# A two-layer adapter network on one core: which queue issues each of the first loads, and in which order

## The chip, the cores and the metric

The kernel runs on one core of a Trainium2 chip. The metric is the device time of one execution in microseconds, the median over several runs. An engine is called by its name in the profile: PE is TensorE (PEld its weight load), ACT is ScalarE, DVE is VectorE, POOL is GpSimd, SP is SyncE. SPq and ACTq are the instructions that SP and ACT spend on starting transfers.

## The reference

The input `x` is 32 sequences of 32 tokens with 512 features in float32, 1024 tokens in all. There are two layers, each made of a conditioning part and a mixture part; `itok_*` hold one adapter number per sequence.

```python
# layer 0, per token n of sequence b
Bx  = einsum('bni,bri->bnr', x, B[ids0])          # c0B, 8 adapters of rank 16
c   = einsum('bnr,bor->bno', Bx, A[ids0])         # c0A
h   = einsum('nd,erd->ner', c, A) * top2_softmax(c @ W_router.T)   # f0A, f0Wr
x   = x + c @ W_base.T + b_base + 2 * einsum('ner,eor->no', h, B)  # f0W, f0b, f0B
# layer 1: a base matrix (c1W) with gated adapters (c1A, c1B, c1Wr, a bias of 5 for ids1),
# then four gated adapters (f1A, f1B, f1Wr), and again x + the result
```

## The kernel before, in words

Everything is held in SBUF at once: `x` as 8 tiles of 128 tokens (tiles 0 to 3 are the first half), and each weight in one buffer. The weights are multiplied together on the chip first (`M1` = f0W by c0A and so on), so that the tokens see short products only. Nearly all operands have to be transposed on PE (`transposes`, L768, the matmul at L773), then copied out of PSUM by ACT in a rounded form `_hi`, and DVE makes the rest `_lo` (L498); a product in full precision is three passes, hi·hi (L783), hi·lo (L787) and lo·hi (L791).

Nothing plans the work: each engine has one list of instructions written out by hand, and semaphores tie the lists together. A load has its own semaphore `ld[...]`, which goes up by 16 as it lands. The queues before the change are these.

- SP (L278 to L297) starts, in this order, c0B, x2, x3, the two small loads of `ids_i` (L281, L282), f0W (1 MB in one), c0A, f0A, five loads into `rows_sb`, the second half of x (1 MB), c1W (1 MB), f0B, c1A, c1B, f1B. Then it stores the result tile by tile.
- ACT starts x0 and x1 (L337, L338), then loads its function table and takes up its copies: c0BT_hi (L397), the four x tiles (L359) and their full copies (L365), f0W chunk 0 (L369), c0A_hi (L404, which waits for c0A itself), f0W chunks 1 to 3, H_hi, f0A and the rest.
- POOL makes constants (L309 to L323), the last an affine select (L322), and then waits for c0A, f0B, c1B and f1B in turn to put each in another order (L327).
- DVE makes c0BT_lo, then waits for both ids (L696), copies them into ids_f (L698), and only then makes the four xTs_lo; later c0A_lo and the f0W_lo.
- PE (L928 to L1023) warms up (L819), then does c0B, x0, x1, x2, x3, `spread_ids` (L825, which needs ids_f), `h0` on tiles 0 and 1 and on tiles 2 and 3 (each L783, L787, L791), f0W, f0A, the two transposes of `rows_sb`, the product M1 (L783 to L791 with c0A), the narrow product (L961), and after that the second half of x, c1W, and everything that belongs to the tokens.

f0W, c0B, x, f0A and c1W are read in runs of 2 KB or more; c0A, f0B and c1B are read in runs of 256 bytes (`four_rows`), 1024 runs for each.

Of the kernel before, what the change touches and what calls it, by code (L numbers as in the profile page):

```python
# [5 lines left out]
P = 128  # L6
# [18 lines left out]
def adaln_ffn_two_layers(nc, x, ids0, ids1, c0A, c0B, f0W, f0b, f0Wr, f0A, f0B, c1W, c1Wr, c1A, c1B, f1A, f1B, f1Wr, out):  # L25
# [29 lines left out]
    TPB = 2  # L55
    BPT = P // S
# [16 lines left out]
    with ExitStack() as ctx:  # L73
        def sb(name, shape, dt=F32):
            return ctx.enter_context(nc.sbuf_tensor(name, shape, dt))
# [23 lines left out]
        ids_i = sb("ids_i", [BPT, NB + TILES], I32)  # L99
# [67 lines left out]
        ld = {k: sem("ld_" + k) for k in ("c0B", "x0", "x1", "x2", "x3", "xh1", "c0A", "f0W", "f0A", "rows", "ids",  # L167
                                          "f0B", "c1W", "c1A", "c1B", "f1B")}
# [107 lines left out]
        @block.sync  # L276
        def _(sp):
            sp.dma_start(c0B_sb[:, :], er_rows(c0B)).then_inc(ld["c0B"], 16)  # L278
            sp.dma_start(x_sb[:, 2, :], x_tok[:, 2, :]).then_inc(ld["x2"], 16)
            sp.dma_start(x_sb[:, 3, :], x_tok[:, 3, :]).then_inc(ld["x3"], 16)  # L280
            sp.dma_start(ids_i[:, 0:NB], ids0.rearrange("(a b) -> a b", a=1).to_broadcast([BPT, NB])).then_inc(ld["ids"], 16)  # L281
            sp.dma_start(ids_i[:, NB:NB + TILES], ids1.rearrange("(i q) -> q i", q=BPT),  # L282
                         allow_slow_non_contiguous=True).then_inc(ld["ids"], 16)
            sp.dma_start(f0W_sb[:, :, :], f0W.rearrange("(k p) d -> p k d", p=P)).then_inc(ld["f0W"], 16)
            sp.dma_start(c0A_sb[:, :, :, :].rearrange("p e j r -> p e (j r)"), four_rows(c0A)).then_inc(ld["c0A"], 16)
            sp.dma_start(f0A_sb[:, :], er_rows(f0A)).then_inc(ld["f0A"], 16)
            sp.dma_start(rows_sb[0:ER4, :], er_rows(f1A)).then_inc(ld["rows"], 16)
            sp.dma_start(rows_sb[ER4:NPP, :], f1Wr).then_inc(ld["rows"], 16)
            sp.dma_start(rows_sb[F0WR_AT:F0WR_AT + E, :], f0Wr).then_inc(ld["rows"], 16)
            sp.dma_start(rows_sb[C1WR_AT:C1WR_AT + E, :], c1Wr).then_inc(ld["rows"], 16)  # L290
            sp.dma_start(rows_sb[B_AT:NR, 0:P], f0b.rearrange("(c p) -> c p", p=P)).then_inc(ld["rows"], 16)
            sp.dma_start(x_sb[:, HALF:TILES, :], x_tok[:, HALF:TILES, :]).then_inc(ld["xh1"], 16)
            sp.dma_start(c1W_sb[:, :, :], c1W.rearrange("(p j) d -> p j d", j=C)).then_inc(ld["c1W"], 16)
            sp.dma_start(f0B_sb[:, :, :, :].rearrange("p e j r -> p e (j r)"), four_rows(f0B)).then_inc(ld["f0B"], 16)
            sp.dma_start(c1A_sb[:, :], er_rows(c1A)).then_inc(ld["c1A"], 16)
            sp.dma_start(c1B_sb[:, :, :, :].rearrange("p e j r -> p e (j r)"), four_rows(c1B)).then_inc(ld["c1B"], 16)
            sp.dma_start(f1B_sb[:, :, :, :].rearrange("p e j r -> p e (j r)"), four_rows(f1B)).then_inc(ld["f1B"], 16)  # L297

            for i in range(TILES - 1):
                sp.wait_ge(y_out, acted(i))  # L300
                sp.dma_start(out_tok[:, i, :], out_sb[:, i, :]).then_inc(stored, 16)
            sp.wait_ge(tile7_left_out, 1)
            sp.dma_start(out_tok[:, 7, 0:D // 2], out_sb[:, 7, 0:D // 2]).then_inc(stored, 16)
            sp.wait_ge(stored, 16 * (TILES + 1))

        @block.gpsimd
        def _(pool):

            nc.gpsimd.memset(ident[:, :], 0.0).then_inc(pool_step, 1)  # L309
            pool.wait_ge(pool_step, 1)  # L310
            nc.gpsimd.affine_select(out=ident[:, :], in_=ident[:, :], compare_op=ALU.not_equal, fill=1.0, base=0,
                                    pattern=[[-1, P]], channel_multiplier=1).then_inc(consts_made, 1)
            nc.gpsimd.memset(batch_row[:, :, :], 0.0).then_inc(pool_step, 1)
            pool.wait_ge(pool_step, 2)
            nc.gpsimd.affine_select(out=batch_row[:, :, :], in_=batch_row[:, :, :], compare_op=ALU.not_equal, fill=1.0,
                                    base=0, pattern=[[-1, BPT], [0, S]], channel_multiplier=1).then_inc(batch_row_made, 1)
            nc.gpsimd.iota(part_i[:, :], pattern=[[0, 1]], base=0, channel_multiplier=1).then_inc(consts_made, 1)
            nc.gpsimd.iota(expert_i[:, :], pattern=[[1, E]], base=0, channel_multiplier=0).then_inc(consts_made, 1)

            nc.gpsimd.memset(at_least[:, :, :], 0.0).then_inc(pool_step, 1)  # L320
            pool.wait_ge(pool_step, 3)
            nc.gpsimd.affine_select(out=at_least[:, :, :], in_=at_least[:, :, :], compare_op=ALU.is_gt, fill=LEAST,  # L322
                                    base=0, pattern=[[1, E], [-1, E]], channel_multiplier=0).then_inc(consts_made, 1)  # L323

            def repack(k, src, dst):
                pool.wait_ge(ld[k], 16)
                nc.gpsimd.tensor_copy(dst, src[:, :, :, :].rearrange("p e j r -> p j e r")).then_inc(repacked, 1)  # L327

            repack("c0A", c0A_sb, c0A_er[:, :, :, :])
            repack("f0B", f0B_sb, f0B_er[:, :, :, :])  # L330
            repack("c1B", c1B_sb, c1B_er[:, :, :, :])
            for h in range(TPB):
                repack("f1B", f1B_sb, f1B_er[:, :, h, :, :])

        @block.scalar
        def _(act):
            act.dma_start(x_sb[:, 0, :], x_tok[:, 0, :]).then_inc(ld["x0"], 16)  # L337
            act.dma_start(x_sb[:, 1, :], x_tok[:, 1, :]).then_inc(ld["x1"], 16)  # L338

            exps_done = [0]  # L340

# [409 lines left out]
        def _(pe):  # L751
# [179 lines left out]
            pe.wait_ge(ld["c0B"], 16)  # L931
            done("c0B", transposes(fill("c0B"), C, lambda c: c0B_sb[:, c * P:(c + 1) * P]))
            for i in range(HALF):
                pe.wait_ge(ld[f"x{i}"], 16)
                x_tile(i)
            spread_ids()
            h0(0, range(0, TPB))
            h0(0, range(TPB, HALF))
            pe.wait_ge(ld["f0W"], 16)
            for j in range(C):  # L940
                f0W_T(j)
            pe.wait_ge(ld["f0A"], 16)
# [3 lines left out]
            b = fill("rows")  # L946
# [104 lines left out]
```

## Time and profile before

| what | us |
|---|---|
| median of 3 runs | 69.87 (69.74 to 70.28) |
| the profiled execution, its own time | 70.26 |
| its span, first to last instruction | 68.5 |
| PE busy | 63.3 (92%) |
| DVE busy | 41.8 (61%) |
| ACT busy | 29.9 (44%) |
| POOL busy | 4.3 (6%) |
| bytes moved | 8.25 MB, of which 6.07 MB read |

The profiled execution took 1.76 us more than its span, which lies outside the instructions. A busy share is a mean over the whole span. The granted clock of PE is full (1.00, its level of 2.4 GHz) in every slice of the page.

### The profile page before, as it was taken

The numbers are of one execution on the slowest core, as the hardware profiler recorded it, in microseconds if no ns is written. First come the engines' busy times: TensorE is split into PE (matmuls) and PEld (weight loads), VectorE is DVE, ScalarE is ACT, GpSimd is POOL, SyncE is SP. The second block draws the span as 40 slices with busy tenths as digits, with TensorE's granted clock in tenths as the row PEclk, the third lists the DMA queues.
The fourth block names the chain that finished last, engine by engine and source line by source line (L and its number), as shares of the span: only waits on it lengthen the run. The fifth ranks groups of instructions, "written<-read, shape, count | busy, mean of one in ns | idle before, by whom it ended". The sixth has DMA issues, their size and how long they took to land.

```text
span 68.5 us, 1175 instructions
## 1 busy us (share of the span) xinstructions
PE 63.3 (92%) x406; PEld 56.3 (82%) x406; DVE 41.8 (61%) x176; ACT 29.9 (44%) x65; POOL 4.3 (6%) x17
## 2 busy tenths in 40 slices
PE   3996999899999999999999999999999999999900
PEld 3985999698999998798789999878998896867800
DVE  4205974991469950474779924899588849586120
ACT  0706994990589518678001006103010223759620
POOL 4500000300004600000000000000000000000000
PEclk9999999999999999999999999999999999999999
DMA  0998999999993000000000000000000000164982
GB/s 0 291 365 234 346 333 272 282 415 412 290 259 59 0 0 0 0 0 10 5 0 0 0 0 5 0 0 0 0 0 0 0 10 0 77 230 159 339 327 99
DMA packets 7330, 8.25 MB, mean 120 GB/s; under 512 B 4036, under 2 KB 4296, under 8 KB 7196
## 3 DMA queue, kind: packets, MB, share of 16 engines
q1 hardware_dynamic: 6892, 7.52, 35.0%
q10 hardware_dynamic: 432, 0.66, 2.7%
q8 instruction: 3, 0.05, 0.3%
q14 instruction: 3, 0.02, 0.1%
HBM read 6.07 MB, written 2.10 MB: 119 GB/s over the span
## 4 chain that ended last, share of the span: by engine, by line
PE 76%; DMA 13%; SPq 4%; issue 1%; ACT 1%
PE c L873 16%; DMA f0A_sb<-in_L_ffn_A_dram 13%; PE t L773 8%; PE w L783 5%; PE w L787 5%; PE w L791 5%; PE w L975 5%; PE c L899 3%; PE c L836 3%; PE c L883 3%; PE c L791 3%; PE c L787 3%; PE c L783 3%; PE c L773 3%; PE w L899 3%; PE c L961 1%
## 5 line engine op out<-in xcount | busy, mean ns | idle before, releaser
L873 PE MATMUL c<-Q,xT 128*128 128x204 f32 x64 | 11.9, 337 | 0.0
L873 PEld LDWEIGHTS c<-Q,xT 128*128 128x128 f32 x64 | 10.9, 190 | 0.1
L346 ACT ACTIVATE expd<-shifted 128x32 f32<-128x32 f32 (+2 forms) x8 | 1.8, 222 | 11.6 <-DVE shifted L626 8.7
L646 DVE SCALAR_TENSOR_TENSOR gated<-picked,inv,c 128x128 f32<-128x128 f32 x16 | 4.6, 344 | 0.1
L819 PE MATMUL w<-gatedT 128*128 128x128 f32 x12 | 2.9, 434 | 1.1 <-DVE gatedT L687 1.1
L659 DVE SCALAR_TENSOR_TENSOR xT<-c,bcol,xT 128x512 f32<-128x512 f32 x4 | 2.9, 748 | 1.5 <-PE c L791 1.5
L378 ACT CAST gatedT_hi<-t 128x512 fp32r<-128x512 f32 x2 | 1.2, 586 | 5.9 <-PE t L773 5.9
L975 PE MATMUL w<-ppT,c1W_sb 128*128 128x68 f32 x32 | 3.7, 273 | 0.0
L390 ACT COPY gatedT<-t 128x256 f32<-128x256 f32 (+1 forms) x3 | 1.3, 444 | 5.4 <-PE t L773 5.4
L659 DVE SCALAR_TENSOR_TENSOR xT<-w,bcol,xT 128x512 f32<-128x512 f32 x4 | 3.0, 749 | 1.1 <-PE w L791 1.1
L975 PEld LDWEIGHTS w<-ppT,c1W_sb 128*128 128x128 f32 x32 | 3.7, 192 | 0.0
L819 PEld LDWEIGHTS w<-gatedT 128*128 128x128 f32 x12 | 2.6, 330 | 1.1 <-DVE gatedT L687 1.1
L498 DVE TENSOR_TENSOR xTs_lo<-t,xTs_hi 128x512 fp32r<-128x512 f32 x4 | 2.6, 681 | 0.7 <-ACT xTs_hi L359 0.7
L498 DVE TENSOR_TENSOR gatedT_lo<-t,gatedT_hi 128x512 fp32r<-128x512 f32 x2 | 1.4, 692 | 2.5 <-ACT gatedT_hi L378 2.5
L394 ACT COPY x_sb<-w 128x512 f32<-128x512 f32 x4 | 2.4, 588 | 1.1 <-PE w L925 0.5
L498 DVE TENSOR_TENSOR f0WT_lo<-c,f0WT_hi 128x512 fp32r<-128x512 f32 x4 | 2.6, 684 | 0.4 <-ACT f0WT_hi L369 0.4
L498 DVE TENSOR_TENSOR xTs_lo<-c,xTs_hi 128x512 fp32r<-128x512 f32 x4 | 2.6, 683 | 0.1
L498 DVE TENSOR_TENSOR c0BT_lo<-t,c0BT_hi 128x512 fp32r<-128x512 f32 x1 | 0.7, 690 | 3.2 <-ACT c0BT_hi L397 3.2
L773 PE MATMUL c<-ident,x_sb 128*128 128x128 f32 x16 | 2.1, 276 | 0.5 <-DMA x_sb<-in_x_dram 0.5
L773 PE MATMUL t<-ident,gated 128*128 128x128 f32 x16 | 2.6, 276 | 0.0
L365 ACT COPY xT<-c 128x512 f32<-128x512 f32 x4 | 2.3, 612 | 0.7 <-DVE xTs_lo L498 0.7
L365 ACT COPY xT<-t 128x512 f32<-128x512 f32 x4 | 2.5, 616 | 0.3 <-DVE xTs_lo L498 0.3
(177 smaller groups left out, 152.8 us busy)
## 6 DMA issues: line engine op xcount, KB each, us to landing
out_dram<-x_sb SPq DMA_DIRECT2D x7, 256.0 KB, 2.5
f0W_sb<-in_L_ffn_W_base_dram SPq DMA_DIRECT2D x1, 1024.0 KB, 7.6
x_sb<-in_x_dram SPq DMA_DIRECT2D x1, 1024.0 KB, 8.3
c1W_sb<-in_L_cond_W_dram SPq DMA_DIRECT2D x1, 1024.0 KB, 11.3
x_sb<-in_x_dram ACTq DMA_DIRECT2D x2, 256.0 KB, 4.1
x_sb<-in_x_dram SPq DMA_DIRECT2D x2, 256.0 KB, 4.5
c0B_sb<-in_L_cond_B_dram SPq DMA_DIRECT2D x1, 256.0 KB, 3.1
c0A_sb<-in_L_cond_A_dram SPq DMA_DIRECT2D x1, 256.0 KB, 8.6
```

The costliest lines, as they stand in the source:

```text
L365: nc.scalar.copy(xT[:, :, i * P:(i + 1) * P], cols(t, P)).then_inc(xT_ready, 1)
L498: return nc.vector.tensor_tensor(lo, full, hi.bitcast(F32), ALU.subtract).then_inc(lo_ready, 1)
L646: last = nc.vector.scalar_tensor_tensor(out=gated[:, tiles[k], :].rearrange("p (e r) -> p e r", r=R), in0=pk[:, k, :].unsqueeze(2).to_broa ...
L659: nc.vector.scalar_tensor_tensor(out=xT[:, j, s], in0=x1T_bank(h, j)[:, :], scalar=bcol[:, j:j + 1], in1=xT[:, j, s], op0=ALU.add, op1=ALU ...
L773: last = nc.tensor.transpose(dst[0:m, c * k:(c + 1) * k], s, ident[0:k, 0:k])
L783: nc.tensor.matmul(dst, a[c][0], b[c][0], start=start and c == 0, stop=False, skip_group_check=True)
L787: nc.tensor.matmul(dst, a[c][1], b[c][0], start=False, stop=False, skip_group_check=True)
L791: last = nc.tensor.matmul(dst, a[c][0], b[c][1], start=False, stop=stop and c == n - 1, skip_group_check=True)
L819: nc.tensor.matmul(wide[1][:, 0:P], gatedT1[:, 0:P], gatedT1[:, 0:P], start=True, stop=True)
L873: last = nc.tensor.matmul(cbank[i // TPB][:, o:o + NQ], xT[:, c, i * P:(i + 1) * P], Q[:, c, :], start=(c == 0 and i % TPB == 0), stop=(c ...
L899: nc.tensor.matmul(b[:, at:at + P], xT[:, c, i * P:(i + 1) * P], ident[:, :], is_transpose=True, start=(at == 0), stop=False, skip_group_c ...
L975: last = nc.tensor.matmul(wide[1][:, c * NPP:(c + 1) * NPP], c1W_sb[:, j, c * P:(c + 1) * P], ppT[:, j, :], start=(j == 0), stop=(j == C - ...
```

## The change

Only the loads change: the engine that starts each, and the order in each engine's list. Every computing instruction is as it was.

- SP starts c0B, x1, the left half of x3's columns, the first two of f0W's four blocks of rows, f0A, then the five loads into rows_sb, the second half of x, c1W and the rest as before.
- ACT starts x0, x2, the right half of x3, the last two blocks of f0W, and c0A, all ahead of its table load.
- POOL starts both ids behind its last affine select.
- PE waits for 32 in place of 16 at x3 and f0W, since each is now two loads.

```diff
         @block.sync
             sp.dma_start(c0B_sb[:, :], er_rows(c0B)).then_inc(ld["c0B"], 16)
-            sp.dma_start(x_sb[:, 2, :], x_tok[:, 2, :]).then_inc(ld["x2"], 16)
-            sp.dma_start(x_sb[:, 3, :], x_tok[:, 3, :]).then_inc(ld["x3"], 16)
-            sp.dma_start(ids_i[:, 0:NB], ids0.rearrange("(a b) -> a b", a=1).to_broadcast([BPT, NB])).then_inc(ld["ids"], 16)
-            sp.dma_start(ids_i[:, NB:NB + TILES], ids1.rearrange("(i q) -> q i", q=BPT),
-                         allow_slow_non_contiguous=True).then_inc(ld["ids"], 16)
-            sp.dma_start(f0W_sb[:, :, :], f0W.rearrange("(k p) d -> p k d", p=P)).then_inc(ld["f0W"], 16)
-            sp.dma_start(c0A_sb[:, :, :, :].rearrange("p e j r -> p e (j r)"), four_rows(c0A)).then_inc(ld["c0A"], 16)
+            sp.dma_start(x_sb[:, 1, :], x_tok[:, 1, :]).then_inc(ld["x1"], 16)
+            sp.dma_start(x_sb[:, 3, 0:D // 2], x_tok[:, 3, 0:D // 2]).then_inc(ld["x3"], 16)
+            sp.dma_start(f0W_sb[:, 0:TPB, :], f0W_k[:, 0:TPB, :]).then_inc(ld["f0W"], 16)
             sp.dma_start(f0A_sb[:, :], er_rows(f0A)).then_inc(ld["f0A"], 16)
...
         @block.gpsimd
...
+            pool.dma_start(ids_i[:, 0:NB], ids0.rearrange("(a b) -> a b", a=1).to_broadcast([BPT, NB])).then_inc(ld["ids"], 16)
+            pool.dma_start(ids_i[:, NB:NB + TILES], ids1.rearrange("(i q) -> q i", q=BPT),
+                           allow_slow_non_contiguous=True).then_inc(ld["ids"], 16)
...
         @block.scalar
             act.dma_start(x_sb[:, 0, :], x_tok[:, 0, :]).then_inc(ld["x0"], 16)
-            act.dma_start(x_sb[:, 1, :], x_tok[:, 1, :]).then_inc(ld["x1"], 16)
+            act.dma_start(x_sb[:, 2, :], x_tok[:, 2, :]).then_inc(ld["x2"], 16)
+            act.dma_start(x_sb[:, 3, D // 2:D], x_tok[:, 3, D // 2:D]).then_inc(ld["x3"], 16)
+            act.dma_start(f0W_sb[:, TPB:C, :], f0W_k[:, TPB:C, :]).then_inc(ld["f0W"], 16)
+            act.dma_start(c0A_sb[:, :, :, :].rearrange("p e j r -> p e (j r)"), four_rows(c0A)).then_inc(ld["c0A"], 16)
...
             for i in range(HALF):
-                pe.wait_ge(ld[f"x{i}"], 16)
+                pe.wait_ge(ld[f"x{i}"], 32 if i == 3 else 16)
...
-            pe.wait_ge(ld["f0W"], 16)
+            pe.wait_ge(ld["f0W"], 32)
```

## Rows read from the trace of the kernel before

**Rows 1.** The chain that ended last, in order of time: start us, us, what

```profile
3.83 9.07 DMA f0A_sb<-in_L_ffn_A_dram
```

**Rows 2.** Timeline of PE's weight loads: start us, us, engine line op tile form xcount [idle before]

```profile
4.65 0.72 PEld L773 LDWEIGHTS t<-ident,x_sb 128*128 128x128 f32 x4
6.15 0.86 PEld L773 LDWEIGHTS c<-ident,x_sb 128*128 128x128 f32 x8 [0.77 <-DMA x_sb<-in_x_dram]
...
7.41 0.30 PEld L825 LDWEIGHTS w<-ids_f,batch_row 128*128 128x128 f32 x2
...
8.57 0.54 PEld L791 LDWEIGHTS w<-xTs_lo,c0BT_hi 128*128 128x128 f32 x4
...
9.99 0.54 PEld L791 LDWEIGHTS w<-xTs_lo,c0BT_hi 128*128 128x128 f32 x4
10.51 2.00 PEld L773 LDWEIGHTS c<-ident,f0W_sb 128*128 128x128 f32 x16
12.94 0.56 PEld L773 LDWEIGHTS t<-ident,f0A_sb 128*128 128x128 f32 x4 [0.44 <-DMA f0A_sb<-in_L_ffn_A_dram]
13.61 0.56 PEld L773 LDWEIGHTS t<-ident,rows_sb 76*128 76x128 f32 x4
...
14.39 0.77 PEld L783 LDWEIGHTS w<-f0WT_hi,c0A_hi 128*128 128x128 f32 x4
...
20.75 3.65 PEld L975 LDWEIGHTS w<-ppT,c1W_sb 128*128 128x128 f32 x32
```

**Rows 3.** Transfer of x1 (L338, ACT's list): duration of its issue in ns, start, landing

```profile
L338 ACTq DMA_DIRECT2D x_sb<-in_x_dram x1: 455/455/455, 1.2 to 1.2; - x1
...
DMA to landing us min/median/max: 4.9/4.9/4.9
```

**Rows 4.** Transfer of x2 (L279, SP's list), the same columns

```profile
L279 SPq DMA_DIRECT2D x_sb<-in_x_dram x1: 417/417/417, 1.2 to 1.2; - x1
...
DMA to landing us min/median/max: 4.3/4.3/4.3
```

**Rows 5.** Timeline of DVE

```profile
6.64 0.17 DVE L698 CAST ids_f<-ids_i 4x40 f32<-4x40 int32 x1 [0.23 <-DMA ids_i<-in_itok_B_dram]
...
7.46 1.29 DVE L498 TENSOR_TENSOR xTs_lo<-c,xTs_hi 128x512 fp32r<-128x512 f32 x2
8.67 0.68 DVE L498 TENSOR_TENSOR xTs_lo<-t,xTs_hi 128x512 fp32r<-128x512 f32 x1
```

**Rows 6.** Windows of the load phase: stretch, busy time by engine, PE clock, DMA share, GB/s

```profile
2.00:5.50 3.50, 3.50 (x18) 3.11 (x16) 0.23 (x2) 1.34 (x2) 0.62 (x5) 1.00 0.95 351
5.50:6.50 1.00, 0.47 (x5) 0.35 (x4) 0.69 (x1) 0.74 (x2) 0.00 (x0) 1.00 0.78 166
6.50:10.50 4.00, 4.00 (x37) 4.00 (x35) 3.22 (x9) 3.52 (x7) 0.00 (x0) 1.00 1.06 333
10.50:13.00 2.50, 2.25 (x20) 2.06 (x18) 1.78 (x3) 1.67 (x4) 0.61 (x1) 1.00 1.09 258
```

**Rows 7.** Timeline of ACT

```profile
1.67 1.28 ACT L397 ACT_TABLE_LOAD   x1 [1.67 <-PEq L1038]
5.11 0.58 ACT L397 CAST c0BT_hi<-t 128x512 fp32r<-128x512 f32 x1 [2.16 <-PE t L773]
...
11.30 0.59 ACT L369 CAST f0WT_hi<-c 128x512 fp32r<-128x512 f32 x1 [0.93 <-PE c L773]
11.92 0.62 ACT L404 CAST c0A_hi<-c0A_sb 128x512 fp32r<-128x512 f32 x1
12.44 1.55 ACT L369 CAST f0WT_hi<-c 128x512 fp32r<-128x512 f32 x3
```

**Rows 8.** Timeline of POOL

```profile
2.48 0.29 POOL L322 TENSOR_SCALAR_AFFINE_SELECT at_least<-at_least 128x64 f32<-128x64 f32 x1
11.95 0.61 POOL L327 COPY c0A_er<-c0A_sb 128x512 f32<-128x512 f32 x1 [9.17 <-DMA c0A_sb<-in_L_cond_A_dram]
```

**Rows 9.** Timeline of SP's list: the issue of f0A

```profile
3.83 1.62 SPq L286 DMA_DIRECT2D f0A_sb<-in_L_ffn_A_dram  x1
```

More of the change, by code:

```diff
@@ L207, in adaln_ffn_two_layers @@
         out_tok = out.rearrange("b s d -> (b s) d").rearrange("(i p) d -> p i d", p=P)
+        f0W_k = f0W.rearrange("(k p) d -> p k d", p=P)
         def er_rows(w):
```

## The prediction

> **What bounds the kernel now.** I read the chain of waits first. Its last 52 us are PE work with hardly a gap, and what stands ahead of that is one transfer: f0A is issued at 3.83 and lands 9.07 us later, at 12.90 [rows 1]. So from 12.9 on the kernel is bound by PE's own list, and only what lets that list start earlier can pay. The next view is the timeline of PE's weight loads, because a weight load is the first part of a matmul that a missing operand stops. It has two idle stretches that a transfer ended: 0.77 us ahead of x1 at 6.15, and 0.44 us ahead of f0A at 12.94 [rows 2]. These 1.21 us are all that a change of loads alone can win. Between the two PE is full: x1 and x2 take 0.86 us for 8 transposes (0.43 a tile, say 0.45), then x3, the ids, h0, and f0W from 10.51 [rows 2]. Third, the windows say how the loads flow: 351 GB/s from 2.0 to 5.5, then 166 for one microsecond, 333 until 10.5 and 258 until 13.0 [rows 6]. The transfer engines are as good as busy throughout (share 0.78 to 1.09), so a load can go earlier mostly by going ahead of another.
>
> **Part 1: x1 goes to SP's second place, x2 to ACT's.** Both second places are issued at 1.2. The one on ACT's list landed 4.9 us later, at about 6.1 [rows 3], the one on SP's list 4.3 us later, at about 5.5 [rows 4]. I take the places to keep their times. x1 then lands at 5.5, just as PE has done x0's weight loads (4.65 + 0.72 = 5.37, [rows 2]): it starts at about 5.5 in place of 6.15. x2 now has the place that landed at 6.1, and PE would want it at 5.95, so it starts at about 6.15, where x1 started before. PE is then one tile ahead: 0.45 us. Bounds: 0 if the order of landing turns round as well, 0.65 if x2 also comes at 5.95. I take 0.45, since it is what the two landings give. x3 in two halves has the same bytes on both lists; it is wanted at 6.6 and landed early enough before for a start at 6.97 without idle [rows 2]. I cost it at nothing; were it late, each tenth would go straight off the 0.45.
>
> **Part 2: the ids on GpSimd's queue.** Before, the ids ended DVE's wait at 6.64, and everything behind is in DVE's order: ids_f, then the four xTs_lo at about 0.62 each, the second done at about 8.1, the fourth at 9.35 [rows 5]. PE takes the second with the weight load at 8.57 and the fourth at 9.99, and ids_f at 7.41 [rows 2]. So the slack was 0.45, 0.65 and 0.6. With PE 0.45 ahead, the first of these is used up: ids that land later than about 6.6 delay PE one for one. The issue itself can't start before POOL has done its last select, at 2.77 [rows 8], 0.3 to 0.7 later than SP issued them. The trace has no transfer from GpSimd. The nearest rows are those of ACT and SP: issued at 1.2, landed 4.3 to 4.9 later, in a busy stretch [rows 3, 4]. From below: two issues of 0.45 each, and the second at 3.2 with a landing 3 us later since these are few bytes and stand behind no x tile in a list of their own, 6.2: cost 0 (it can't win, x1's landing is in front). From above: issues that each last 1.6 us as f0A's did [rows 9] and a landing 4.3 after the start of the second, 4.4 + 4.3 = 8.7: cost 2.1 us. I take a landing of 6.7, cost 0.1, nearer to the low end, because 166 GB/s in the stretch in which the ids were served [rows 6] looks like a cost of their place in SP's list that a list of their own does not have. This is the weakest number of the sum.
>
> The Trainium skill, page "DMA: Bandwidth & Descriptors", section "Anatomy of one DMA — SWDGE (gpsimd) path", puts a transfer from GpSimd at about 2.0 us fixed. By that the second, issued about 3.8, would land at 5.8 plus what the busy engines add, and the 0.1 would be 0; no row here shows it.
>
> **Part 3: f0W in halves.** PE wants f0W at 10.51 - 0.45 - the 0.1 given back = 10.15 or so. Bytes ahead of its end are c0B, four tiles of x (5 x 0.262 MB) and 1.05 MB, 2.36 MB in all. By 5.5 some 1.27 MB are in (2.0 to 5.5 at 351 GB/s, and 0.04 before, [rows 6]), so 1.09 MB remain. At 351 that is 3.1 us, to 8.6; with the slow microsecond still there (0.17 MB in it, then 333) 9.3. The transfer engines don't end together: by the same sum f0W would have landed at 9.3 before, and PE could use it by 10.51, so up to 1.2 us come on top. That gives 9.1 to 10.5, the middle 9.8: hidden behind h0. Where it is at the late end, 0.35 us are lost.
>
> The Trainium skill, page "DMA: Bandwidth & Descriptors", section "Rules for kernel authors", says that spreading transfers over issuing engines doesn't raise bandwidth, and that two halves of one transfer serialize. What the rows have against it is only the slow microsecond, which begins when ACT's list is empty [rows 6]; by the page this stays, f0W lands at the late end, and the gain of the whole change falls by 0.35.
>
> **Part 4: f0A ahead of c0A, and rows ahead of it too.** f0A's issue took 1.62 us behind c0A's 1024 short runs [rows 9]; now it is issued at about 2.5 and right behind f0W's first half. From 8.6 the bytes up to f0A, c0A and rows_sb are 0.69 MB; at the slow rate of 258 GB/s [rows 6] these take 2.7 us, to 11.3, and with a spread of 0.5 to 1.2 us 11.8 to 12.5 for the last of them. f0A is the first. PE wants it at 12.51 - 0.35 = 12.15: the wait of 0.44 goes. What is late next is rows_sb: PE took it at 13.61, 0.11 after f0A's last weight load [rows 2]; it will be wanted at 12.8, and has now its issues at 3 to 5 us.
>
> **Part 5: c0A last on ACT's list.** It was there at 11.9 before, when both POOL and ACT took it (11.95 and 11.92, [rows 7, 8]). ACT takes it between f0W's chunk 0 and chunks 1 to 3. Each chunk costs 0.52, so with c0A landing at L the last chunk is done at L + 2.1. The fourth matmul of M1 wants it 0.7 after M1's start, and M1 starts at 14.39 - 0.8 = 13.6: L may be up to 12.2. My last landing of part 4 is 11.8 to 12.5, so the cost is 0 to 0.3; I take 0.05. Further below zero it can't go, since PE's order is fixed. From above, see the third rival.
>
> **Part 6: three more issues on ACT.** At 0.46 each (x1's, [rows 3]) they end at about 3.1 in place of 1.65, so the table load of 1.28 us goes to 3.1 to 4.4. ACT sat idle 2.16 us until 5.11 [rows 7]: hidden, with 0.7 left. If c0A's issue blocked as f0A's did (1.62), the table would be there at 5.5 and c0BT_hi 0.4 late; x1's copy would still be ahead of h0. Cost nothing.
>
> **Everything later.** The other loads on SP are issued earlier and wait behind less. c1W is taken at 20.75 without an idle [rows 2], then 19.9. PE's list and all copies move together. No cost.
>
> **The sum.** 0.45 (x1) + 0.44 (f0A) - 0.1 (ids) - 0.05 (c0A) = 0.74, less 0.05 for a rows_sb or f0W that comes a little late: 0.69 us. The profiled execution would go from 70.26 to 69.57, its span from 68.5 to 67.8. The profiled run is 0.39 above the median of the runs; from the median, 69.87 - 0.69 = 69.18, I say 69.2.
>
> **The rivals.**
> - *The stream is the bound (no change).* The loads up to rows_sb flow no faster than before and PE only waits elsewhere: it starts x1 earlier and then waits at f0W, f0A or rows_sb until the old times. For: the transfer share is near 1 [rows 6], and rows_sb was taken within 0.11 us of its turn. Against: the slow microsecond, and c0A and f0A change places. Time: between 69.5 and 69.9, at its middle 69.7.
> - *The ids come late (slower).* The place is DVE's wait for ids, ahead of every xTs_lo, and PE's spread_ids. It costs one for one from a landing at 6.6, and eats the whole gain from about 7.5. With issues of 1.0 us each and 4.3 us to land from the second's start: 3.8 + 4.3 = 8.1, 1.5 lost, 0.9 won: 70.5. For: the select ends only at 2.77 and the rows of other queues say 4.3 to 4.9. Against: few bytes.
> - *c0A starves (slower).* c0A's many short runs share each transfer engine with SP's long ones, in turns. If each of its turns lets several long runs by, then f0A, rows_sb and the 1.05 MB of x's second half pass first: 8.6 + (0.69 + 1.05) MB / 0.333 = 13.8, 1.6 after the latest time that costs nothing: 0.9 - 1.6 = 0.7 slower, 70.6. For: the lists share the engines. Against: x1 and x2, issued together, landed 0.6 apart, about one tile's time, so one list's transfer went whole before the other's [rows 3, 4]. The Trainium skill, page "DMA: Bandwidth & Descriptors", section "Queues, rings and completion order", has each engine take turns among queues by packets of some 9 to 17 descriptors; that agrees with a tile going whole, and by it c0A would need four or more turns, which is this rival's mechanism.
>
> **How the numbers follow.** Forecast 0.47, the stream 0.22, late ids 0.17, c0A 0.12, something else 0.02. A measurement of this kernel can tell about 1% from no change, 0.70 us. The forecast lies right at that edge (69.17): of its own range, 68.7 (all 1.21 us won) to 69.5, I put three quarters below the edge, since where both landings are early 0.9 is won. With a little from the other cases, faster is 0.40; same 0.38 (the rest of the forecast, the stream, mild forms of the late ones); slower 0.22. The likeliest case alone is 68.7 to 69.5; the range for 8 in 10 reaches into the slower rivals: 68.7 to 70.5.
>
> **What would show it.** Right: PE's weight load of x1 starts at about 5.5, no idle ahead of f0A, M1 at about 13.6, the windows without the slow microsecond. Part 2 wrong: an idle of PE at L825 or L791, ended by DVE, and DVE's by ids. Part 5 wrong: an idle at M1's L783 ended by ACT, and ACT's by c0A. Part 3 or 4 wrong: a transfer of f0W, f0A or rows_sb that ends a PE idle. The whole is wrong if PE's order after 13 us has new idles.

## The result, and the profile after

The changed kernel takes 76.07 us (median of 5, 75.66 to 77.50) against 69.87 us: a ratio of 1.086 with a 95% interval of 1.079 to 1.092. The forecast was 69.2 us in a range of 68.7 to 70.5; the time is 5.6 us above that range. The profiled execution has a span of 74.2 us, 5.7 more than before. The ratios here compare fast executions only: an execution that is more than 1.5% above the fastest of its own kernel, as the one of 77.50 us is, counts as slow.

First the timeline of PE's weight loads, the view of [rows 2]; L778, L796, L830 and L980 are the old L773, L791, L825 and L975.

```profile
4.77 0.87 PEld L778 LDWEIGHTS t<-ident,x_sb 128*128 128x128 f32 x4
5.62 1.34 PEld L778 LDWEIGHTS c<-ident,x_sb 128*128 128x128 f32 x8
7.04 0.42 PEld L778 LDWEIGHTS t<-ident,x_sb 128*128 128x128 f32 x4
10.85 0.50 PEld L830 LDWEIGHTS w<-ids_f,batch_row 128*128 128x128 f32 x2 [3.39 <-issue]
11.23 0.98 PEld L788 LDWEIGHTS w<-xTs_hi,c0BT_hi 128*128 128x128 f32 x4
...
15.51 0.97 PEld L796 LDWEIGHTS w<-xTs_lo,c0BT_hi 128*128 128x128 f32 x4
16.42 2.12 PEld L778 LDWEIGHTS c<-ident,f0W_sb 128*128 128x128 f32 x16
18.45 0.57 PEld L778 LDWEIGHTS t<-ident,f0A_sb 128*128 128x128 f32 x4
18.93 0.57 PEld L778 LDWEIGHTS t<-ident,rows_sb 76*128 76x128 f32 x4
...
19.72 0.19 PEld L788 LDWEIGHTS w<-f0WT_hi,c0A_hi 128*128 128x128 f32 x1
20.11 0.19 PEld L788 LDWEIGHTS w<-f0WT_hi,c0A_hi 128*128 128x128 f32 x1 [0.19 <-ACT f0WT_hi L374]
...
21.19 0.88 PEld L792 LDWEIGHTS w<-f0WT_hi,c0A_lo 128*128 128x128 f32 x4
...
26.76 3.65 PEld L980 LDWEIGHTS w<-ppT,c1W_sb 128*128 128x128 f32 x32
```

Set against [rows 2], the loss builds up in three places. `spread_ids` starts at 10.85 and not at 7.41: 3.44 us late, and the line shows an idle of 3.39 us ahead of it. `spread_ids` and the product h0, from there to the first load of f0W, end 5.91 us late (16.42 for 10.51): another 2.47 us, of which h0 itself has 2.3, though PE is never idle in it. f0A gives 0.40 back (18.45 for 12.94), since PE doesn't wait for it, and M1 starts 5.33 us late (19.72 for 14.39). In M1 the first pass waits for ACT between its matmuls and the lateness at c1W is 6.01 us (26.76 for 20.75). From there on nothing changes: the chain's last step, ACT's copy of the last tile, is at 71.19 against 65.19.

What PE waits for at 10.85 is in DVE's timeline, the view of [rows 5]: it is the ids, 3.92 us later than the 6.64 of before.

```profile
10.56 0.17 DVE L703 CAST ids_f<-ids_i 4x40 f32<-4x40 int32 x1 [4.03 <-DMA ids_i<-in_itok_B_dram]
...
11.26 1.27 DVE L503 TENSOR_TENSOR xTs_lo<-c,xTs_hi 128x512 fp32r<-128x512 f32 x2
12.46 0.67 DVE L503 TENSOR_TENSOR xTs_lo<-t,xTs_hi 128x512 fp32r<-128x512 f32 x1
```

POOL's timeline, the view of [rows 8], has the two issues, 0.7 us each and right behind the last constant; the transfer started at 3.73 needed 6.8 us to land. It also has c0A, taken at 18.98 and not at 11.95.

```profile
3.04 0.70 POOL L323 DMA_DIRECT2D ids_i<-in_itok_B_dram  x1 [0.27 <-issue]
3.73 0.67 POOL L324 DMA_DIRECT2D ids_i<-in_itok_B_dram  x1
18.98 0.61 POOL L329 COPY c0A_er<-c0A_sb 128x512 f32<-128x512 f32 x1 [14.58 <-DMA c0A_sb<-in_L_cond_A_dram]
```

Two windows of the same kernel explain the slow h0 (columns: busy time with the count of PE, PEld, DVE, ACT, POOL; then the granted clock, the DMA share, GB/s). The first is PE's idle, the second is h0.

```profile
7.46:10.85 3.39, 0.24 (x3) 0.00 (x1) 0.28 (x2) 0.91 (x2) 0.00 (x0) 0.86 1.05 333
11.23:16.42 5.19, 5.19 (x26) 5.19 (x25) 2.46 (x8) 2.35 (x4) 0.00 (x0) 0.50 1.06 369
```

While PE waited, the granted clock fell, and h0 ran at 0.50, the lower level of 1.2 GHz: 5.19 us. Before, the same matmuls took 2.88 us (7.63 to 10.51) at a clock of 1.00. That makes 2.3 us which no row of PE shows as a wait.

ACT's timeline, the view of [rows 7], has c0A as the third place: ACT takes it at 18.95, and f0W's chunks 1 to 3, which M1 wants, stand behind it. The table load, moved to 3.20, is done 0.74 us before it is needed.

```profile
3.20 1.28 ACT L402 ACT_TABLE_LOAD   x1 [3.20 <-issue]
5.22 0.59 ACT L402 CAST c0BT_hi<-t 128x512 fp32r<-128x512 f32 x1 [0.74 <-PE t L778]
...
17.32 0.59 ACT L374 CAST f0WT_hi<-c 128x512 fp32r<-128x512 f32 x1 [3.57 <-PE c L778]
18.95 0.62 ACT L409 CAST c0A_hi<-c0A_sb 128x512 fp32r<-128x512 f32 x1 [1.05 <-DMA c0A_sb<-in_L_cond_A_dram]
19.48 1.55 ACT L374 CAST f0WT_hi<-c 128x512 fp32r<-128x512 f32 x3
```

Why c0A is that late shows in the view of the DMA queues, from 11 to 13 us (q1 is SP's list, q10 ACT's; packets, MB, share of the 16 engines):

```profile
q1 hardware_dynamic: 295, 0.57, 89.1%
q10 hardware_dynamic: 294, 0.08, 17.6%
```

and from 13.5 to 16 us:

```profile
q1 hardware_dynamic: 198, 0.97, 99.2%
q10 hardware_dynamic: 197, 0.05, 9.5%
```

The two lists move one packet each in turn, 295 to 294 and 198 to 197. The turns are even over short times too: in windows of 0.2 us, with about two packets for each of the 16 engines, the counts are 33 to 33 (from 11.0) and 25 to 26 (from 12.0). A packet of c0A is 256 bytes; one of SP's list is 2 KB, and later, when c1W is under way, 8 KB. So c0A gets an eighth of the bytes and then a twentieth, and its 1024 packets outlast f0A, rows_sb, the second half of x and much of c1W. This holds from about 9 us on; between 4 and 5 us, in the same trace, ACT's list moved 121 packets to SP's 92.

### The profile page after: what moved, and what is told of

Same layout as the page of the kernel before. It is cut to its first block, busy times and chain, and to the rows that moved or that the text cites. A ratio compares the mean times of both kernels' runs of the same rounds, so it can differ in the third digit from the quotient of the medians.

```text
span 74.2 us, 1177 instructions
## 1 busy us (share of the span) xinstructions
PE 66.8 (90%) x406; PEld 59.4 (80%) x406; DVE 41.9 (57%) x176; ACT 30.4 (41%) x65; POOL 6.3 (9%) x19
## 4 chain that ended last, share of the span: by engine, by line
PE 81%; DMA 9%; POOL 3%; issue 1%; ACT 1%; DVE 0%; POOLq 0%
PE c L878 15%; DMA ids_i<-in_itok_B_dram 9%; PE w L788 8%; PE w L796 7%; PE w L792 7%; PE t L778 7%; PE c L778 5%; PE w L980 5%; PE c L904 3%; PE c L841 3%; PE c L888 3%; PE c L796 3%; PE c L792 3%; PE c L788 3%; PE w L904 2%
## 5 line engine op out<-in xcount | busy, mean ns | idle before, releaser
L980 PE MATMUL w<-ppT,c1W_sb 128*128 128x68 f32 x32 | 3.7, 273 | 0.0
L980 PEld LDWEIGHTS w<-ppT,c1W_sb 128*128 128x128 f32 x32 | 3.7, 192 | 0.0
L374 ACT CAST f0WT_hi<-c 128x512 fp32r<-128x512 f32 x4 | 2.1, 588 | 3.6 <-PE c L778 3.6
L529 DVE TENSOR_TENSOR H_full<-w,mask 128x512 f32<-128x512 f32 x2 | 1.4, 692 | 3.9 <-PE w L796 3.9
L830 PE MATMUL w<-ids_f,batch_row 128*128 128x40 f32 x2 | 0.6, 410 | 3.2 <-DVE ids_f L703 3.2
L788 PE MATMUL w<-xTs_hi,c0BT_hi 128*128 128x256 f32 (+1 forms) x12 | 3.4, 427 | 0.0
L830 PEld LDWEIGHTS w<-ids_f,batch_row 128*128 128x128 f32 x2 | 0.5, 313 | 3.4 <-issue 3.4
L796 PE MATMUL w<-xTs_lo,c0BT_hi 128*128 128x256 f32 (+1 forms) x12 | 3.2, 408 | 0.0
L792 PE MATMUL w<-xTs_hi,c0BT_lo 128*128 128x256 f32 (+1 forms) x12 | 3.2, 408 | 0.0
L796 PEld LDWEIGHTS w<-xTs_lo,c0BT_hi 128*128 128x128 f32 x12 | 2.7, 283 | 0.2
```

The lines of the kernel that those rows point to most:

```text
L788: nc.tensor.matmul(dst, a[c][0], b[c][0], start=start and c == 0, stop=False, skip_group_check=True)
L792: nc.tensor.matmul(dst, a[c][1], b[c][0], start=False, stop=False, skip_group_check=True)
L796: last = nc.tensor.matmul(dst, a[c][0], b[c][1], start=False, stop=stop and c == n - 1, skip_group_check=True)
L980: last = nc.tensor.matmul(wide[1][:, c * NPP:(c + 1) * NPP], c1W_sb[:, j, c * P:(c + 1) * P], ppT[:, j, :], start=(j == 0), stop=(j == C - ...
```

## The experiments

The theory after the result was: two loads come late independently, the ids (3.4 us of waiting, then 2.3 us of half clock) and c0A, and the second is mostly hidden behind the first. The rivals were that one of them is the whole cause, or that the ids are late only because c0A is beside them.

**ids_back.** The changed kernel, ids on SP's list again.

```diff
             sp.dma_start(x_sb[:, 3, 0:D // 2], ...).then_inc(ld["x3"], 16)
+            sp.dma_start(ids_i[:, 0:NB], ...).then_inc(ld["ids"], 16)
+            sp.dma_start(ids_i[:, NB:NB + TILES], ...).then_inc(ld["ids"], 16)
             sp.dma_start(f0W_sb[:, 0:TPB, :], f0W_k[:, 0:TPB, :]).then_inc(ld["f0W"], 16)
...
-            pool.dma_start(ids_i[:, 0:NB], ...).then_inc(ld["ids"], 16)
-            pool.dma_start(ids_i[:, NB:NB + TILES], ...).then_inc(ld["ids"], 16)
```

> The changed kernel with both ids back on SP's list, behind x3's half. My theory has two separate late loads, and c0A's lateness is hidden behind the ids': c0A still lands at 18 to 19 us, PE runs out of work at about 14 and can't end the first product of M1 before about 21, with its clock fallen in the idle time: 75 to 78 us, no better than the changed kernel's 76.07. Rival A (the ids are the only cause, c0A is late only beside them): 69.5 to 70.5 us, c0A by 12 or 13.

Measured: 74.31 us (72.66 to 75.11, 4 runs). Rival A falls: DVE took the ids at 7.84 us, 2.7 earlier than in the changed kernel (though 1.2 later than before the change), and still the fastest of the four executions is 2.7 us slower than the kernel before, the median 4.4. The profile, of an execution of 74.14 us, lays the second loss open. The weight loads have an idle of 2.49 us ahead of M1:

```profile
14.15 0.30 PEld L954 LDWEIGHTS c<-ident,rows_sb 84*128 84x128 f32 x3
16.95 0.28 PEld L788 LDWEIGHTS w<-f0WT_hi,c0A_hi 128*128 128x128 f32 x1 [2.49 <-ACT c0A_hi L409]
...
20.23 0.88 PEld L796 LDWEIGHTS w<-f0WT_lo,c0A_hi 128*128 128x128 f32 x4
```

c0A landed at 16.3 here, 2 us ahead of what the theory said, so the time is a little under its 75 to 78. The clock fell again after the idle: from 16.95 to 20.20 the granted clock was 0.51.

**c0A_back.** The changed kernel, c0A on SP's list between f0W's first half and f0A.

```diff
             sp.dma_start(f0W_sb[:, 0:TPB, :], f0W_k[:, 0:TPB, :]).then_inc(ld["f0W"], 16)
+            sp.dma_start(c0A_sb[:, :, :, :].rearrange("p e j r -> p e (j r)"), four_rows(c0A)).then_inc(ld["c0A"], 16)
             sp.dma_start(f0A_sb[:, :], er_rows(f0A)).then_inc(ld["f0A"], 16)
...
-            act.dma_start(c0A_sb[:, :, :, :].rearrange("p e j r -> p e (j r)"), four_rows(c0A)).then_inc(ld["c0A"], 16)
```

> The changed kernel with c0A back on SP's list, between the first half of f0W and f0A; ids stay on GpSimd's queue. My theory: c0A there by 13, the 0.7 us of stalls in M1 gone, but the ids' wait of 3.2 us and the half clock in h0 (2.3 us) stay: 75.0 to 75.6 us. Rival B (c0A's transfer on ACT's list is what delays the ids): ids land before 8 and the time is under 71.5.

Measured: 74.25 us (73.70 to 74.36), ratio 1.060 (1.053 to 1.067). c0A landed at 11.8, and M1 runs without a wait. Rival B falls: the ids landed at 10.35, as late as before. The time is 0.8 below the forecast, because the clock fell later within h0: it was 1.00 from 10.88 to 11.70 and 0.50 from 11.70 to 15.10, so that h0 took 4.37 us at a mean of 0.61 and not 5.19 at 0.50.

```profile
7.04:10.66 3.62, 0.23 (x3) 0.00 (x0) 0.28 (x2) 0.79 (x2) 0.00 (x0) 1.00 1.09 335
10.88:15.25 4.37, 4.37 (x26) 4.37 (x26) 2.63 (x8) 2.34 (x4) 0.61 (x1) 0.61 1.08 332
```

**ids_alone.** The kernel before, with the ids alone moved from SP's list to POOL, behind the last affine select.

```diff
-            sp.dma_start(ids_i[:, 0:NB], ...).then_inc(ld["ids"], 16)
-            sp.dma_start(ids_i[:, NB:NB + TILES], ...).then_inc(ld["ids"], 16)
...
+            pool.dma_start(ids_i[:, 0:NB], ...).then_inc(ld["ids"], 16)
+            pool.dma_start(ids_i[:, NB:NB + TILES], ...).then_inc(ld["ids"], 16)
```

> The kernel before with only the ids moved to GpSimd's queue. My theory: issues of 0.7 us each, a landing near 10, PE idle about 3 us ahead of spread_ids, the clock at half for h0: 75 to 76 us. Rival (the third queue is slow only beside two full ones, and ACT's list is empty from about 5 us here): landing near 8, 71 to 72 us with the clock kept.

Measured: 73.86 us (73.56 to 74.84), ratio 1.055 (1.050 to 1.061). This one edit carries two thirds of the loss. The ids landed at 10.0 (DVE took them at 10.02), although ACT's list had only x0 and x1 to move, so the rival's "only beside two full queues" falls. The time is 1.1 us under the forecast; the profile, of an execution of 74.84 us, has h0 at half clock, and the other executions are 0.9 to 1.3 us shorter, a spread as between the h0 of c0A_back and that of the changed kernel. Their mean granted clock over the span, 0.976 against 0.953 of the profiled one, fits that: c0A_back has 0.976 and the changed kernel 0.954.

**c0A_alone.** The kernel before, c0A moved to ACT's list behind x1.

```diff
-            sp.dma_start(c0A_sb[:, :, :, :].rearrange("p e j r -> p e (j r)"), four_rows(c0A)).then_inc(ld["c0A"], 16)
...
             act.dma_start(x_sb[:, 1, :], x_tok[:, 1, :]).then_inc(ld["x1"], 16)
+            act.dma_start(c0A_sb[:, :, :, :].rearrange("p e j r -> p e (j r)"), four_rows(c0A)).then_inc(ld["c0A"], 16)
```

> The kernel before with only c0A moved to ACT's list, behind x1. Theory (each transfer engine takes one run of c0A, 18 ns, for one run of SP's list, 84 ns for 2 KB and 314 ns for 8 KB): c0A's 64 runs an engine pass beside f0W, f0A and the first of x's second half, so it lands near 12 to 13 and not beside c1W: 69.8 to 71 us. Rival (c0A on ACT's list starves wherever it starts): lands after 16, 73 us or more.

Measured: 70.20 us (69.70 to 70.48, 10 runs), ratio 1.004 (1.000 to 1.008): no difference worth a name. ACT's list does not starve c0A as such. It landed at 8.2, 3.7 us earlier than before, and f0A landed at 11.2. The theory had put c0A at 12 to 13 by turns of one packet each; here the turns were not even. From 5 to 7 us ACT's list, with c0A's 256 bytes, moved over four packets for each one of SP's:

```profile
q10 hardware_dynamic: 1044, 0.27, 59.3%
q1 hardware_dynamic: 236, 0.36, 56.0%
```

That is the stretch in which SP's list had the ids among its transfers; ids_third has 1031 to 218 there. Why SP's list gave way then, no run shows. What was won for those loads was paid by the ids, which landed at 7.8 in place of 6.6, as DVE shows:

```profile
7.79 0.17 DVE L698 CAST ids_f<-ids_i 4x40 f32<-4x40 int32 x1 [1.25 <-DMA ids_i<-in_itok_B_dram]
```

**c0A_back_warm.** Is the slow h0 the clock? c0A_back, with PE kept busy while it waits.

```diff
+            warm(14)
             spread_ids()
             h0(0, range(0, TPB))
```

> c0A_back with 14 more of the warm-up matmuls ahead of spread_ids, so that PE is busy while the ids are on their way; nothing reads what they write. My theory: the ids land no earlier (10.4), but the clock stays at full and h0 takes 2.9 us in place of the 4.4 that it took in c0A_back's profile: 1.4 to 1.5 us less, 72.8 us. Rival (h0 is slow because its xTs_lo operands arrive late, not by the clock): no change, 74.2 us.

Measured: 72.78 us (72.39 to 73.29), ratio 1.044 (1.036 to 1.052), 1.5 us less than c0A_back. The first window is the added work, the second h0:

```profile
7.67:10.80 3.13, 3.13 (x31) 3.13 (x30) 0.83 (x3) 0.97 (x3) 0.00 (x0) 1.00 1.11 332
11.02:13.87 2.85, 2.85 (x27) 2.85 (x25) 2.08 (x7) 2.11 (x4) 0.62 (x1) 1.00 1.02 264
```

h0 is back at 2.85 us with the clock at 1.00, and it started no earlier (11.02 against 10.88). DVE's xTs_lo ran from 10.07 to 12.5 there and from 10.47 to 12.9 in c0A_back, nearly the same; the rival, late xTs_lo operands, falls.

**changed_warm.** The same 14 matmuls in the changed kernel, c0A still last on ACT's list.

```diff
+            warm(14)
             spread_ids()
```

> The changed kernel with 14 more warm-up matmuls ahead of spread_ids, as in c0A_back_warm. My theory (two losses that hide one another): h0 is 2.3 us shorter, but c0A still lands at 16 to 19, so PE waits at M1 instead: 74.3 to 76 us, a gain well under that of c0A_back_warm. Rival (clock and ids are the loss, c0A adds 0.7 at most): 73.0 to 73.7 us.

Measured: 77.35 us (75.33 to 78.89, 4 runs). Only the fastest is inside the 74.3 to 76 expected, and all are above the rival's 73.0 to 73.7, which falls. The spread is too wide for a difference from the changed kernel either way. The profile, of the longest of the four, shows how one loss stands behind the other: h0 ended three microseconds earlier, and M1 then waited 4.08 us for c0A, which landed at 20.0.

```profile
16.32 0.30 PEld L955 LDWEIGHTS c<-ident,rows_sb 84*128 84x128 f32 x3
20.70 0.29 PEld L788 LDWEIGHTS w<-f0WT_hi,c0A_hi 128*128 128x128 f32 x1 [4.08 <-ACT c0A_hi L409]
...
22.32 1.61 PEld L792 LDWEIGHTS w<-f0WT_hi,c0A_lo 128*128 128x128 f32 x4
```

In that idle the clock fell, so that M1's second pass took 1.61 us in weight loads where it took 0.88. In this execution the gain at h0 was lost to the same mechanism one stage later, a case which the expectation had not priced.

**c0A_guarded.** Does c0A wait for the long packets of SP's list? ids_back, with those held back until c0A has landed.

```diff
+            sp.wait_ge(ld["c0A"], 16)
             sp.dma_start(x_sb[:, HALF:TILES, :], x_tok[:, HALF:TILES, :]).then_inc(ld["xh1"], 16)
```

> ids_back (c0A last on ACT's list) in which SP waits for c0A before it starts the second half of x and all behind it. My theory (c0A is late since each of its short runs waits for a long run of SP's list, at the end the 8 KB ones of c1W): c0A lands by 12, M1 starts at its time, 69.8 to 71 us unless c1W is then late. Rival (short runs are slow behind f0W's half on ACT's own list): c0A after 14, 73 us or more.

Measured: 71.55 us (71.42 to 71.93), ratio 1.028 (1.025 to 1.031). c0A landed at 12.6 (a start at 2.7 and 9.9 us), 3.7 us earlier than in ids_back with the same lists, and M1 started at 13.98. The rival falls. My own numbers were a little low: c0A by 12, and 69.8 to 71 us. What remains is the price of the guard, which came at x's second half and not at c1W:

```profile
13.98 0.53 PEld L789 LDWEIGHTS w<-f0WT_hi,c0A_hi 128*128 128x128 f32 x3
...
19.27 0.86 PEld L779 LDWEIGHTS t<-ident,x_sb 128*128 128x128 f32 x8 [1.48 <-DMA x_sb<-in_x_dram]
```

**ids_first.** ids_alone, with the two issues moved to the head of POOL's list.

```diff
         def _(pool):
+            pool.dma_start(ids_i[:, 0:NB], ...).then_inc(ld["ids"], 16)
+            pool.dma_start(ids_i[:, NB:NB + TILES], ...).then_inc(ld["ids"], 16)
             nc.gpsimd.memset(ident[:, :], 0.0).then_inc(pool_step, 1)
```

> ids_alone with the two issues at the head of POOL's list, ahead of its constants: issued at about 0.7 and 1.4 in place of 3.0 and 3.7. My theory (a fixed 3 us from the end of the issue to the first packet of GpSimd's queue, then a turn with the other queues): first packets at about 5, landing 7.5 to 8, 70.8 to 71.6 us. Rival (that queue is served only when the others have passed some of theirs, whenever it is issued): landing still near 10, 73.9 us.

Measured: 70.18 us (69.77 to 70.70, 10 runs), ratio 1.005 (1.001 to 1.009). They were issued at 1.28 and 1.97, since POOL's list begins later than supposed, and landed at 7.9, in the range given; the time is 0.6 better than its range. Between the end of the second issue (2.64) and 4.95 us no packet of GpSimd's own queue moved at all, only SP's and ACT's; its 64 packets follow between 4.95 and 7.6, beside 386 of SP's, so not in turns of one for one:

```profile
q1 hardware_dynamic: 386, 0.75, 95.5%
q10 hardware_dynamic: 46, 0.06, 6.3%
q0 software_dynamic: 64, 0.00, 1.6%
```

**ids_twice.** Is that delay GpSimd's own? ids_alone, with both loads issued once more at the end of POOL's list, when nothing else is being loaded, into a buffer that nothing reads.

```diff
+            pool.dma_start(ids_q[:, 0:NB], ...).then_inc(ids_again, 16)
+            pool.dma_start(ids_q[:, NB:NB + TILES], ...).then_inc(ids_again, 16)
+            pool.wait_ge(ids_again, 32)
```

> ids_alone with the same two loads issued a second time from POOL, into a buffer that nothing reads, at the end of its list (about 25 us), when no load is left. Theory A (most of the 6.3 us is contention with the full queues): the second pair lands 2 to 2.5 us after its issue. Theory B (the lag is GpSimd's own): 4 us or more even on quiet queues.

Measured in one execution (73.93 us, as ids_alone). The queues from the issue of the second pair to 2.3 us later, and the pair's time from issue to landing:

```profile
q0 software_dynamic: 64, 0.00, 1.7%
issues: line engine op xcount, KB each, median us to landing
ids_q<-in_itok_B_dram POOLq DMA_DIRECT2D x1, 0.5 KB, 1.7
ids_q<-in_itok_B_dram POOLq DMA_DIRECT2D x1, 0.1 KB, 2.0
```

The same 64 packets land in 1.7 and 2.0 us on quiet queues and in 6.3 and 6.4 beside the first loads of the same execution. Theory A's number came, and B's 4 us or more fell. Most of the difference lies ahead of the first packet: on quiet queues it moved 1.1 us after the first issue had begun (24.40 for 23.28), beside the first loads 4.2 us after (7.26 for 3.02). From the first packet to the last it was 1.1 us and 2.3, from there to the landing 0.4 and 0.5. So a wait in turns among moving packets can explain at most about 1.3 us of the 4.5. The two pairs differ in one thing more: the second is also the second use of that list, and no run separates this from the quiet queues. The Trainium skill, "DMA: Bandwidth & Descriptors", section "Anatomy of one DMA — SWDGE (gpsimd) path", gives about 2.0 us fixed for a transfer of GpSimd. By that rule both pairs would take 2.0 us and hardly more; the trace agrees for the second pair, at 1.7 and 2.0, and not for the first, at 6.3 and 6.4.

**both_back.** The changed kernel with ids_back's and c0A_back's edits together: x1 and x2 exchanged, x3 and f0W in halves.

```diff
             sp.dma_start(x_sb[:, 3, 0:D // 2], ...).then_inc(ld["x3"], 16)
+            sp.dma_start(ids_i[:, 0:NB], ...).then_inc(ld["ids"], 16)
+            sp.dma_start(ids_i[:, NB:NB + TILES], ...).then_inc(ld["ids"], 16)
             sp.dma_start(f0W_sb[:, 0:TPB, :], ...).then_inc(ld["f0W"], 16)
+            sp.dma_start(c0A_sb..., four_rows(c0A)).then_inc(ld["c0A"], 16)
...
-            pool.dma_start(ids_i...)
-            act.dma_start(c0A_sb...)
```

> The changed kernel with the ids and c0A both back on SP's list (ids behind x3's half, c0A between f0W's first half and f0A). What is left is x1 and x2 exchanged and x3 and f0W in halves. My theory (the two moved loads are the whole loss): 69.5 to 70.5 us. Rival (the halves cost too, since x3 in halves landed at 6.7 to 7.0 in place of 6.3): 71 us or more.

Measured: 70.10 us (69.45 to 70.49, 10 runs), ratio 1.005 (1.002 to 1.008). The two moved loads are the whole loss, to within half a per cent. The rest of the change wins nothing. x1 landed early and its weight load began at 5.50 us, but x1 and x2 then took 1.72 us for their eight transposes, where ids_on_act (below) took 0.90. Each weight load was slower, here first and there second (durations in ns: least, median, most):

```profile
L778 PEld LDWEIGHTS c<-ident,x_sb x8: 230/230/230, 5.5 to 7.0; 128*128 128x128 f32 x8
L773 PEld LDWEIGHTS c<-ident,x_sb x8: 138/140/141, 5.2 to 6.0; 128*128 128x128 f32 x8
```

The trace keeps the granted clock as dated stretches, and the first of them, at 1.00, begins at 7.25 us here and at 4.01 in ids_on_act. In all the other traces too, the first weight load of 140 ns in place of 230 starts within 0.1 us of that time: 5.17 in the kernel before, 6.51 in the changed one. For the time ahead of it the views print 1.00 too, though nothing is recorded there; that PE was at its lower clock until then is inferred from the pace.

**ids_third and ids_on_act.** Two tries at a faster order. ids_third: SP starts c0B, x1, both ids, x3, f0W, f0A; ACT x0, x2, c0A.

```diff
-            sp.dma_start(x_sb[:, 2, :], x_tok[:, 2, :]).then_inc(ld["x2"], 16)
-            sp.dma_start(x_sb[:, 3, :], x_tok[:, 3, :]).then_inc(ld["x3"], 16)
+            sp.dma_start(x_sb[:, 1, :], x_tok[:, 1, :]).then_inc(ld["x1"], 16)
             sp.dma_start(ids_i[:, 0:NB], ...).then_inc(ld["ids"], 16)
             sp.dma_start(ids_i[:, NB:NB + TILES], ...).then_inc(ld["ids"], 16)
+            sp.dma_start(x_sb[:, 3, :], x_tok[:, 3, :]).then_inc(ld["x3"], 16)
             sp.dma_start(f0W_sb[:, :, :], ...).then_inc(ld["f0W"], 16)
-            sp.dma_start(c0A_sb...)
...
-            act.dma_start(x_sb[:, 1, :], x_tok[:, 1, :]).then_inc(ld["x1"], 16)
+            act.dma_start(x_sb[:, 2, :], x_tok[:, 2, :]).then_inc(ld["x2"], 16)
+            act.dma_start(c0A_sb..., four_rows(c0A)).then_inc(ld["c0A"], 16)
```

> A version from what the runs showed: SP starts c0B, x1, both ids, x3, f0W, f0A and the rest, ACT starts x0, x2 and c0A. If PE's start is bound by x1 and the ids, and c0A passes beside f0W as in c0A_alone: ids by 6.2, spread_ids at about 7.1 and M1 at about 13.9, 69.2 to 69.6 us. Rival (the stream of loads is the bound, f0W and f0A come when they come): 69.8 to 70.3 us.

Measured: 70.21 us (69.86 to 70.56), ratio 1.006 (1.003 to 1.009). ids_on_act: x1 second on SP's list, both ids third on ACT's, the rest as before.

```diff
-            sp.dma_start(x_sb[:, 2, :], x_tok[:, 2, :]).then_inc(ld["x2"], 16)
+            sp.dma_start(x_sb[:, 1, :], x_tok[:, 1, :]).then_inc(ld["x1"], 16)
             sp.dma_start(x_sb[:, 3, :], x_tok[:, 3, :]).then_inc(ld["x3"], 16)
-            sp.dma_start(ids_i...)
...
-            act.dma_start(x_sb[:, 1, :], x_tok[:, 1, :]).then_inc(ld["x1"], 16)
+            act.dma_start(x_sb[:, 2, :], x_tok[:, 2, :]).then_inc(ld["x2"], 16)
+            act.dma_start(ids_i[:, 0:NB], ...).then_inc(ld["ids"], 16)
+            act.dma_start(ids_i[:, NB:NB + TILES], ...).then_inc(ld["ids"], 16)
```

> A second version: the kernel before with x1 on SP's second place, x2 on ACT's, and both ids on ACT's list behind x2, where nothing follows; f0W and c0A on SP as before. If x1 and the ids are what PE's start waits for: ids by 6.6, spread_ids at about 7.1, 69.3 to 69.7 us. Rival (what is won at x1 is given back at f0W, f0A or the clock): 69.8 to 70.2 us.

Measured: 70.12 us (69.62 to 71.04, 12 runs), ratio 1.006 (1.003 to 1.009). Both missed. In ids_third the ids landed at 6.9 (by 6.2 was expected), but x3, now behind them, at 7.7; in ids_on_act the ids landed only at 7.6 (by 6.6 was expected), and the weight loads show x3 late as well, though it stands ahead of everything but c0B and x1:

```profile
5.21 0.90 PEld L773 LDWEIGHTS c<-ident,x_sb 128*128 128x128 f32 x8 [0.43 <-DMA x_sb<-in_x_dram]
7.36 0.42 PEld L773 LDWEIGHTS t<-ident,x_sb 128*128 128x128 f32 x4 [1.24 <-DMA x_sb<-in_x_dram]
```

x1 starts 0.94 us ahead of [rows 2], x3 starts 0.4 behind, and h0 (8.10) nearly 0.5 behind. What one load wins, the next one loses. No version beat the kernel before.

## Why the prediction was wrong

**Part 2, the ids: this step failed, and with it the forecast.** A landing of 6.7 was forecast and 8.7 was the worst bound; it was 10.5. The bound came from rows of SP's and ACT's queues, 4.3 to 4.9 us [rows 3, 4], and the 3 us behind the 6.7 from no row at all. The issues of 0.7 us were within the bounds; the time behind the issue was not, 6.8 us from the start of the second. The argument for the low end, few bytes and a list of their own, did not hold: in the changed kernel none of the 64 packets, of at most 128 bytes each, moved before 7.2 us, 2.8 us after the second issue had ended, and the last moved at 9.7. The slow microsecond, taken for a cost of the ids' place in SP's list, is mostly still there in ids_alone, which has no ids on that list: 221 GB/s from 5.5 to 6.5, where the kernel before moved 166, and 351 ahead of it [rows 6]. In numbers it is 3.44 us of idle where 0.1 was put (ids_alone shows it by itself).

**A term was missing: the clock.** The late rivals were priced one for one. PE's idle of 3.4 us let the granted clock fall and h0 took 2.3 us more. c0A_back_warm shows the cause. The rival of late ids, at 70.5, had the right place with 1.5 us of lateness and no clock.

**Part 5, c0A: failed, the rival's mechanism was right.** A landing of 11.8 to 12.5 was forecast, it was 18.9 (2.65 and 16.3 us). The rival "c0A starves" named the turns, but let only x's second half by, and came to 13.8. From 9 us on the queues show one packet for one, down to the 8 KB packets of c1W. I held against it that x1 and x2 had landed one tile apart, which I read as one list's transfer going whole. That was read from landings of equal loads; the count of packets of each queue in a window would have been the view to ask: in the kernel before it has 208 of SP's list and 152 of ACT's between 2 and 4 us, so both moved at once. But the kernel before had no stretch with short packets on one list and long ones on the other. The Trainium skill, "DMA: Bandwidth & Descriptors", section "Queues, rings and completion order", lets a queue drain a packet of some 9 to 17 descriptors before the next has its turn. Here the turns are of one packet as the trace counts them, one run of c0A's, so c0A needs 64 turns on each of 16 engines and not four to seven; whether the page's packet is another unit than the trace's can't be told from these rows. In the changed kernel this cost only 0.7 us, M1's late operands, since the ids' loss covers it; uncovered, as in ids_back, it costs 2.6 us by the fastest execution and 4.2 by the median, against both_back.

**Part 1, x1: the transfer was right, the gain was not.** x1 landed in time and its weight load started at 5.62 (5.5 forecast). But x1 and x2 took 1.34 us where [rows 2] have 0.86, or 0.17 us a weight load for 0.11; x0's four took 0.87 us, 0.22 each, so the slow pace of the start lasted longer (to 6.51 us, for 5.17 before; see both_back), and x3 started at 7.04, no earlier than the 6.97 of before. Its right half, third on ACT's list, landed 5.3 us after a start at 1.68, at 7.0. So even at the quicker pace x3 would have held PE: the 0.45 was capped by a load that I had cost at nothing. In ids_on_act and ids_third x3 does hold it.

**Part 3, f0W: the second half came too late.** The halves landed at 9.3 and 11.2 (range 9.1 to 10.5, wanted at 10.15). In the changed kernel the ids' wait hides it. In both_back they landed at 9.3 and 9.9. The slow microsecond, whose going or staying was to decide this, did go in the changed kernel (303 GB/s from 5.5 to 6.5, for 166), and f0W's second half was late all the same. The rule of halves cited there is for transfers to disjoint halves of the partitions, and each half here goes to all of them.

**Part 4 and part 6: right.** The wait for f0A went, worth 0.40 of the 0.44. The table load moved to 3.20 and hid, c0BT_hi came at 5.22 against 5.11 [rows 7].

**The rival "the stream is the bound"** fits best what stood behind the two failures: both_back, ids_first, c0A_alone and both new orders are within 0.6% of the kernel before, each with another load early and another one late. It was given 0.22. No run isolates it, and the time at which PE's slow pace ended, different in each trace, bears on the same stretch.

**Left open.** Where GpSimd's transfers spend the first 2.3 us and more after their issue, when no packet of theirs moves: in the making of descriptors, in fetching them, or in a turn; and whether full queues or the first use of the list makes it so long. DVE, at least, was idle for the first part of it (from 2.51 to 5.84 us in the changed kernel). Nor is it known what sets the time at which PE's first transposes quicken: it was 4.01 us in ids_on_act and 7.25 in both_back, with the same work of PE ahead of them, begun within 0.1 us.

## What to carry to other kernels

A small load on which an engine's whole order waits belongs on a queue that is short and fed early; beside full queues its own bytes said nothing of its landing here, and a bound for it has to come from rows of that queue in a like stretch. Two full queues can share the transfer engines one packet for one, as here from 9 us on, so a load cut into short runs is at risk beside long ones if it is wanted soon; count the packets of each queue before you rely on it, as in c0A_alone the short ones passed at four for one. And when PE is dense from start to end, price an idle twice: once as waiting, once for the matmuls behind it at half clock; then ask which load was late behind the one just mended.

## What the runs showed of the hardware

- Two queues in turn, one packet each, from 9 us on in the changed kernel: 295 to 294 packets in 2 us, 0.57 MB to 0.08 MB. Not so in c0A_alone from 5 to 7 us: 236 to 1044.
- The same transfer from GpSimd: 2.0 us to land on quiet queues as the list's second use, 5.9 to 6.8 us beside full ones as its first.
- The first transposes of PE at 230 ns a weight load until 4.0 to 7.25 us, at 140 ns from there on, with no change in PE's work.
- PE idle for 2.5 to 4.1 us: the granted clock at 0.50 to 0.61 in the work behind it, in the changed kernel h0 at 5.19 us for 2.88; with PE kept busy over the same wait, 2.85 us.
